# The 16-point part of the Hadamard transform of W2: butterflies on the vector engines, or a second TensorE pass in the feed-forward part

**Trace summary.** One profiled execution on the slowest core, in us unless ns is written; L12 is line 12 of the kernel. 1 busy time (PEld: TensorE's weight loads), 2 busy tenths in 40 slices (PEclk: granted clock), 3 DMA queues, 4 the chain that ended last, 5 costly groups with the idle time before them and its releaser, 6 DMA issues.

```text
span 877.0 us, 10733 instructions
## 1 busy us (share of the span) xinstructions
PE 824.5 (94%) x3597; PEld 648.7 (74%) x3597; DVE 476.1 (54%) x685; ACT 276.0 (31%) x437; POOL 402.1 (46%) x295
## 2 busy tenths in 40 slices
PE   6869799899899788999999999999999999999997
PEld 2438578678678566878888888888888888888885
DVE  5539777887887987644433433433433433433333
ACT  3525456356356244332212212212212211212111
POOL 2331672972972774664343343343343343343232
PEclk9889699999999898999999999999999999999999
DMA  7856522332255435510210200200210210000112
GB/s 202 164 127 121 151 76 39 88 113 53 42 135 128 152 109 150 132 31 1 56 16 1 58 16 0 57 15 0 56 16 0 56 16 0 24 0 0 49 49 96
DMA packets 172476, 56.87 MB, mean 65 GB/s; under 512 B 155148, under 2 KB 155152, under 8 KB 172440
## 3 DMA queue, kind: packets, MB, share of 16 engines
q1 hardware_dynamic: 172440, 56.42, 26.6%
HBM read 43.79 MB, written 12.60 MB: 64 GB/s over the span
## 4 chain that ended last, share of the span: by engine, by line
PE 77%; DVE 11%; SPq 5%; issue 3%; ACT 2%; POOL 1%; DMA 1%; POOLq 0%; DVEq 0%; ACTq 0%
PE bank L533 24%; PE bank L534 24%; PE bank L535 24%; SPq L378 4%; DVE c_tr L351 3%; DVE c_pp L351 3%; PE bank L637 1%; SPq L394 1%; DVE xt L360 1%; PE bank L613 1%; DVE xa L1003 1%; DVE ot L1118 1%; PE bank L666 1%; DMA wmx<-in_L_wmod_dram 1%; POOL h_lo L1382 1%
## 5 line engine op out<-in xcount | busy, mean ns | idle before, releaser
L367 POOL TENSOR_TENSOR x1res<-x1res,ot 128x512 f32<-128x512 f32 x126 | 163.1, 1294 | 197.7 <-DVE ot L1300 187.5
L533 PE MATMUL bank<-h_hi,f_hi 128*128 128x512 f32 x512 | 202.6, 396 | 5.3 <-DVE ot L1118 2.9
L535 PE MATMUL bank<-h_hi,f_lo 128*128 128x512 f32 x512 | 201.9, 394 | 0.0
L534 PE MATMUL bank<-h_lo,f_hi 128*128 128x512 f32 x512 | 201.6, 394 | 0.0
L1300 DVE TENSOR_TENSOR ot<-bank,gb_bc 128x512 f32<-128x512 f32 x128 | 87.9, 691 | 97.2 <-POOL x1res L367 59.4
L1314 DVE TENSOR_TENSOR hid<-bank,gate 128x512 f32<-128x512 f32 x64 | 44.2, 691 | 167.7 <-PE bank L535 166.9
L533 PEld LDWEIGHTS bank<-h_hi,f_hi 128*128 128x128 f32 x512 | 96.7, 189 | 29.0 <-DVE ot L1118 3.3
L535 PEld LDWEIGHTS bank<-h_hi,f_lo 128*128 128x128 f32 x512 | 96.7, 189 | 21.9
L534 PEld LDWEIGHTS bank<-h_lo,f_hi 128*128 128x128 f32 x512 | 96.8, 189 | 21.6
L952 ACT ACTIVATE gate<-bank 128x512 f32<-128x512 f32 x64 | 38.2, 597 | 231.0 <-PE bank L535 231.0
L533 PE MATMUL bank<-f_hi,hd_hi 128*128 128x512 f32 x256 | 100.0, 391 | 0.0
(11 more groups left out here) (154 smaller groups left out, 1271.2 us busy)
## 6 DMA issues: line engine op xcount, KB each, us to landing
fraw<-in_L_ffn_W_dram SPq DMA_DIRECT2D x256, 32.0 KB, 1.9
wmx<-in_L_wmod_dram SPq DMA_DIRECT2D x4, 1024.0 KB, 5.2
c_raw<-in_L_ffn_W_dram SPq DMA_DIRECT2D x64, 64.0 KB, 2.6
w_hadamard_scratch<-c_tr SPq DMA_DIRECT2D x8, 512.0 KB, 3.9
xt<-_attn_hidden_states_dram SPq DMA_DIRECT2D x16, 256.0 KB, 2.8
x_scratch<-xt SPq DMA_DIRECT2D x16, 256.0 KB, 3.2
x1res<-x_scratch SPq DMA_DIRECT2D x4, 1024.0 KB, 6.8
f2raw<-w_hadamard_scratch SPq DMA_DIRECT2D x8, 512.0 KB, 3.7
```

The lines of the kernel that those rows point to most:

```text
L367: eng.tensor_tensor(xr, xr, ot[:, t % 2, :], ALU.add).then_inc(added, 1)
L533: nc.tensor.matmul(o, l_hi, r_hi, start=first, stop=False)
L534: nc.tensor.matmul(o, l_hi, r_lo, start=False, stop=False)
L535: return nc.tensor.matmul(o, l_lo, r_hi, start=False, stop=last)
```

**Old kernel.**

- time, median of 3 runs: 879.48 us (878.06 to 879.95)
- span of the profiled execution: 877.0 us
- TensorE matmul busy: 824.5 us (94%), 3597 matmuls
- VectorE busy: 476.1 us (54%)
- ScalarE busy: 276.0 us (31%)
- GpSimd busy: 402.1 us (46%)

**Task.**

```python
# x: (4, 512, 512); W1, W3: (2048, 512); W2: (512, 2048)
mod = (silu(c) @ wmod).reshape(4, 6, 1, 512)          # shifts, scales and gates ga, gb
h = layernorm(x) * (1 + ca) + sa
x = x + ga * linear_attention(h, q_w, k_w, v_w, o_w)  # elu(.)+1 features, 16 heads of 32
h = layernorm(x) * (1 + cb) + sb
hidden = silu(h @ W1.T) * (h @ W3.T)                  # (4, 512, 2048)
hidden = fwht(hidden)                                 # Hadamard transform over the 2048
x = x + gb * (hidden @ W2.T)
```

**Patch.** The four butterfly steps are gone; a chunk is stored right after the 128-point matmul is evicted. The scratch is laid out `[128, 16, 512]`, so that 128 rows that follow each other in it are 8 values of the inner index times 16 blocks. The 16-point transform of such a tile is one matmul with `had2_r`, the Hadamard matrix's state after four of its seven steps (8 times a 16-point one on the diagonal). It is done in the feed-forward part, per group and for 2 tiles: the raw tile is split in high and low (`f2z_hi`, `f2z_lo`), two matmuls each into PSUM, and the result is split again from PSUM into `f2_hi`, `f2_lo`. For group 0 this goes to the banks of the output after the gate matmuls of its second half, for the others to the transpose banks at batch 3 of the group before. A group's hidden units are now 16 from each of the 16 blocks of 128, so W1 and W3 are gathered by 32 DMAs of 16 KB for each instead of 16 of 32 KB, the pieces still 128 bytes. `f2z_hi` shares its memory with `xt`, so ScalarE waits for the last stores of x1 before it writes it. `gb_bc` moves, and its load waits for all of `xob_ready` in place of the attention matmuls.

```diff
-    w2t_dram = nc.dram_tensor("w2_hadamard_scratch", [NBLK, P, D], F32, kind="Internal").ap()
+    w2t_dram = nc.dram_tensor("w2_hadamard_scratch", [P, NBLK, D], F32, kind="Internal").ap()
...
-        def butterfly(eng, n, s, u):
-            src, dst = (c_tr, c_pp) if s % 2 == 0 else (c_pp, c_tr)
...
             def store_chunk(n):
-                sp.wait_ge(chunk_step, 8 * (n + 1))
+                sp.wait_ge(chunk_evac, 2 * (n + 1))
...
                 for kt in range(KT):
                     for q in range(NQ):
-                        sp.dma_start(blocks_at(fraw[m], q, kt), blocks_of(w_ap, q, kt)).then_inc(ld_f[m], 16)
+                        k0 = P * kt + Q32 * q
+                        rows = w_ap[:, :, k0:k0 + Q32].rearrange("b (v u) i -> u b v i", u=2)
+                        for u in range(2):
+                            p0 = Q32 * q + NBLK * u
+                            sp.dma_start(fraw[m][p0:p0 + NBLK, kt, :].rearrange("b (v i) -> b v i", i=Q32), rows[u]).then_inc(ld_f[m], 16)
...
-            sp.wait_ge(att_full, NB * KT)
+            sp.wait_ge(xob_ready, NB * TT)
             sp.dma_start(gb_bc[:, :, :], g_dram[:, 1, :].partition_broadcast(P)).then_inc(ld_gb, 16)
...
+            def hadamard2(g, banks):
+                pe.wait_ge(z_lo, g + 1)
+                for i in range(GB):
+                    nc.tensor.matmul(banks[i][:, :], had2_r[:, :], f2z_hi[:, i, :], start=True, stop=False)
+                    mm = nc.tensor.matmul(banks[i][:, :], had2_r[:, :], f2z_lo[:, i, :], start=False, stop=True)
+                mm.then_inc(f2_ps, 1)
...
+                        if first and b == 0 and i == 1 and full is gate_full:
+                            pe.wait_ge(had2_ready, 1)
+                            hadamard2(g, out_ps)
+                    if b == NB - 1 and i == 0 and more:
...
+                        hadamard2(g + 1, tr)
...
-            def weight2_to_hi(g):
+            def weight2_raw_hi(g):
                 act.wait_ge(ld_f2, 16 * g + 16)
-                nc.scalar.activation(f2_hi[:, :, :], f2raw[:, :, :], ACT.Copy).then_inc(f2_hi_done, 1)
+                nc.scalar.activation(f2z_hi[:, :, :], f2raw[:, :, :], ACT.Copy).then_inc(z_hi, 1)
+
+            def weight2_to_hi(g, banks):
+                act.wait_ge(f2_ps, g + 1)
+                for i in range(GB):
+                    mm = nc.scalar.activation(f2_hi[:, i, :], banks[i][:, :], ACT.Copy)
+                mm.then_inc(f2_hi_done, 1)
...
                     if b == 0 and i == 0 and first:
-                        weight2_to_hi(g)
+                        for t in range(TT):
+                            act.wait_ge(st_x1[t], 16 * NB)
+                        weight2_raw_hi(g)
+                    if b == NB - 2 and i == 0 and more:
+                        act.wait_ge(f2_ps, g + 1)
+                        weight2_raw_hi(g + 1)
```

More of the change, by code:

```diff
@@ L117, in build @@
         SW = KT * (P + NH)
-        r_s = region(max(3 * SW * 4 + P * 4, NB * TILE))
+        r_s = region(3 * SW * 4 + 2 * P * 4)
         st32 = put("st32", [P, SW], F32, r_s)
@@ L121, in build @@
         st_lo = put("st_lo", [P, SW], F32R, r_s + 2 * SW * 4)
-        gb_bc = put("gb_bc", [P, NB, D], F32, r_s)
+        had2_r = put("had2_r", [P, P], F32R, r_s + 3 * SW * 4 + P * 4)
         r_lin = region(2 * TILE)
@@ L137, in build @@
         gaob = put("gaob", [P, D], F32, r_go)
+        gb_bc = put("gb_bc", [P, NB, D], F32, r_bias)
         gs = put("gs", [NB, D], F32, r_go)
@@ L145, in build @@
         c_lo = put("c_lo", [P, NBLK, DC], F32R, r_c + 3 * CB)
-        c_pp = put("c_pp", [P, NBLK, DC], F32, r_c + 3 * CB)
         ident = new("ident", [P, P])
@@ L186, in build @@
         f2raw = put("f2raw", [P, GB, D], F32, r_c + 2 * CB)
+        f2z_lo = put("f2z_lo", [P, GB, D], F32R, r_c + 2 * CB)
+        f2z_hi = put("f2z_hi", [P, GB, D], F32R, r_xt)
         ftr = put("ftr", [P, KT, GH], F32, r_lin)
@@ L229, in build @@
         ot_ready, gaob_ready, xob_ready, x1_ready = sem("ot_ready"), sem("gaob_ready"), sem("xob_ready"), sem("x1_ready")
-        chunk_tr, chunk_hi, chunk_lo, chunk_step = sem("chunk_tr"), sem("chunk_hi"), sem("chunk_lo"), sem("chunk_step")
+        chunk_tr, chunk_hi, chunk_lo = sem("chunk_tr"), sem("chunk_hi"), sem("chunk_lo")
+        had2_ready, z_hi, z_lo, f2_ps = sem("had2_ready"), sem("z_hi"), sem("z_lo"), sem("f2_ps")
         ld_xh2, ld_gb, ld_x1 = sem("ld_xh2"), sem("ld_gb"), [sem(f"ld_x1_{b}") for b in range(NB)]
@@ L338, in blocks_at @@
             return tile[Q32 * q:Q32 * q + Q32, kt, :].rearrange("j (v i) -> j v i", i=Q32)
-        def butterfly(eng, n, s, u):
[L344 to L347, removed]
-            src, dst = (c_tr, c_pp) if s % 2 == 0 else (c_pp, c_tr)
-            a = src[:, :, :].rearrange("p (n u h) d -> p n u (h d)", u=2, h=1 << s)
-            o = dst[:, :, :].rearrange("p (n u h) d -> p n u (h d)", u=2, h=1 << s)
-            eng.tensor_tensor(o[:, :, u, :], a[:, :, 0, :], a[:, :, 1, :], (ALU.add, ALU.subtract)[u]).then_inc(chunk_step, 1)
         def add_residual(eng, b, t):
@@ L396, in store_chunk @@
             def store_chunk(n):
-                sp.wait_ge(chunk_step, 8 * (n + 1))
-                sp.dma_start(w2t_dram[:, :, n * DC:(n + 1) * DC].rearrange("b p d -> p b d"), c_tr[:, :, :]).then_inc(st_chunk, 16)
+                sp.wait_ge(chunk_evac, 2 * (n + 1))
+                sp.dma_start(w2t_dram[:, :, n * DC:(n + 1) * DC], c_tr[:, :, :]).then_inc(st_chunk, 16)
             def load_xt(b, t):
@@ L421, in load_f, with rows_of @@
                     for q in range(NQ):
-                        sp.dma_start(blocks_at(fraw[m], q, kt), blocks_of(w_ap, q, kt)).then_inc(ld_f[m], 16)
+                        k0 = P * kt + Q32 * q
[3 more added lines that the diff above has]
+                            sp.dma_start(fraw[m][p0:p0 + NBLK, kt, :].rearrange("b (v i) -> b v i", i=Q32), rows[u]).then_inc(ld_f[m], 16)
+            def rows_of(w_ap, g):
+                per = P // NG
+                return w_ap.rearrange("(b p) i -> b p i", p=P)[:, bass.ds(g * per, per), :]
             def load_f_group(g):
                 sp.wait_ge(f_tr, 2 * g - 1)
-                load_f(0, W1[bass.ds(g * GH, GH), :])
+                load_f(0, rows_of(W1, g))
                 sp.wait_ge(f_tr, 2 * g)
-                load_f(1, W3[bass.ds(g * GH, GH), :])
+                load_f(1, rows_of(W3, g))
             def load_f2(g):
-                sp.dma_start(f2raw[:, :, :], w2t_dram[bass.ds(g * GB, GB), :, :].rearrange("b p d -> p b d")).then_inc(ld_f2, 16)
+                rows = w2t_dram.rearrange("p b d -> (p b) d")[bass.ds(g * GB * P, GB * P), :]
+                sp.dma_start(f2raw[:, :, :], rows.rearrange("(i q) d -> q i d", q=P)).then_inc(ld_f2, 16)
             sp.dma_start(cs[:, :], c).then_inc(ld_c, 16)
@@ L469, in _ @@
                 if b == NB - 1:
-                    load_f(0, W1[0:GH, :])
+                    load_f(0, rows_of(W1, 0))
                 if b >= 1:
@@ L480, in _ @@
                 if b == NB - 1:
-                    load_f(1, W3[0:GH, :])
+                    load_f(1, rows_of(W3, 0))
                     sp.wait_ge(kv_full, KT * NB)
@@ L514, in _ @@
             sp.dma_start(x1res[3][:, :, :], x1_of(3)).then_inc(ld_x1[3], 16)
-            sp.wait_ge(f2_ready, 1)
+            sp.wait_ge(f2_ps, 1)
             load_f2(1)
@@ L518, in _ @@
                 load_f_group(g)
-                sp.wait_ge(f2_ready, g)
+                sp.wait_ge(f2_ps, g)
                 load_f2(g)
@@ L738, in _, with ffn @@
             pe.wait_ge(ot_ready, NB * TT - 1)
-            def ffn(g, par, b):
+            def hadamard2(g, banks):
[4 more added lines that the diff above has]
+                mm.then_inc(f2_ps, 1)
+            def ffn(g, par, b, more):
                 n = (g * NB + b) * GB
@@ L756, in ffn @@
                         mm.then_inc(full, 1)
+                        if first and b == 0 and i == 1 and full is gate_full:
+                            pe.wait_ge(had2_ready, 1)
+                            hadamard2(g, out_ps)
+                    if b == NB - 1 and i == 0 and more:
+                        if first:
+                            pe.wait_ge(val_act, act_at[("h2", NB - 1, KT - 1)] + 1)
+                        else:
+                            pe.wait_ge(f2_ready, g + 1)
+                        hadamard2(g + 1, tr)
                     if first and b + 1 < NB:
@@ L771, in _ @@
             for b in range(NB):
-                ffn(0, 0, b)
+                ffn(0, 0, b, True)
             with pe.Fori(1, NG - 1, 2) as g:
@@ L775, in _ @@
                     for b in range(NB):
-                        ffn(g + (1 - par), par, b)
+                        ffn(g + (1 - par), par, b, True)
             for b in range(NB):
-                ffn(NG - 1, 1, b)
+                ffn(NG - 1, 1, b, False)
         @block.scalar
@@ L953, in ffn @@
                     if b == 0 and i == 0 and not first:
```

(46 more changed lines are left out.)

**Estimate beforehand.** TensorE was taken to bound the kernel, without a gap in the feed-forward part and with waits on VectorE in attention. Terms -20 - 2 + 7.3 + 2.5 + 7 = -5.2 us gave 874 us, range 864 to 886.

**After the run.** The edit hardly moved the run time (+0.36%).

| kernel | time, median | ratio to before, 95% interval |
|---|---|---|
| before | 879.84 us (16 runs) | |
| changed | 883.63 us (16 runs) | 1.0036 [1.0026, 1.0046] |

The change made the kernel slower by 0.36%, about 3.2 us. The profiled execution has a span of 882.8 us, against 877.0 us before.

A forecast was written before the change was run, and what follows sets the result against it.

The forecast's parts named there:

- the wait for the first tile: Feed-forward part: the first new matmul needs the raw tile, which waits for the last x1 stores; 2.5 us of wait.
- a wait of 7 us for batch 3's x1: Feed-forward part: 64 smaller weight DMAs delay this load some 12 us; slack takes about half, TensorE waits 7 us.
- The gain: Attention part: without butterflies about 20 of 22.8 us of TensorE waits come back, and fewer gaps give 2 us of clock.
- The matmuls, 7.3 us: Full feed-forward part: 32 new TensorE matmuls at 0.229 us each cost 7.3 us.
- The rival named as the strongest way to a slower kernel: SyncE's queue: small DMAs cost like large, 38 us for 64; TensorE stands 15 us or more; about 886 us; slower 0.24.

**Why the prediction was wrong.**

**The main cause.** Taking the butterflies away was worth 25.2 us (with them left out and nothing in their place the kernel took 855.5 us, ratio 0.9714 [0.9684, 0.9743]). The second pass and what came with it cost 28.3 us (1.0036 less 0.9714, times 880), of which the 32 new matmuls are only 7.3 us at 0.229 us each; the prediction had put 16.8 us for all of it. Most of the rest comes from SyncE's one queue of DMAs. W1 and W3 came in as twice as many DMAs of half the size, which held back the stores and loads behind them, and the split of the first W2 tile waited for the last stores of x1 to land. With the large DMAs put back and the first tile in memory of its own the kernel took 868.7 us (0.9877 [0.9854, 0.9901]), 14.0 us less than the changed one, with the same matmuls (the match of the hidden units to W2's rows is left out in it).

The steps that failed are these: the wait for the first tile was put at 2.5 us and measured 10.9 us, the cost of the small DMAs in the attention part was left out and came to 6.6 us, and a wait of 7 us for batch 3's x1 was added to the first, which in fact covered it. The measured time lies within the stated range of 864 to 886 us all the same, but the kernel got 3.2 us slower where a gain of 5.2 us was forecast.

Point by point:

- **The gain.** I forecast 20 us of waits and 2 us of clock. TensorE's idle time in the attention part fell by 19.4 us without the butterflies, as forecast; its busy time fell by 6.3 us for the same matmuls, and there the 2 us of clock were too few.
- **The matmuls, 7.3 us.** No run isolates them, but the traces bear the rate out: from 400 to 850 us TensorE is busy without a gap in either kernel, with 1964 matmuls before and 1963 in the changed one, 24 of them new. With the large DMAs and the tile in memory of its own the feed-forward part took 561.4 us against 546.1 us without a second pass; of these 15.3 us, 7.3 are the matmuls by rate, 5.5 the wait for the first tile and 1.1 a wait for a hidden tile's low part, and 1.4 are left.
- **The first tile, forecast at 2.5 us.** It was 10.9 us, and this is the term that was mis-sized most. The prediction went by when the x1 stores are issued and gave nothing for their landing. The last of them was issued as TensorE's wait began and took 7.7 us to land, and the two splits took 2.3 us after it. The landing could be read before: the same stores took 7.9 us (median) in the kernel before. SyncE's order adds to it: the stores go out only after the load of `gb_bc`, which waits until 316.7 us for the last residual bias, and after the last chunk's store, which takes 7.3 us. So they left 12.2 us after the feed-forward part's first matmul, against 9.9 us in the kernel before; no run isolates what the order costs. After the 10.9 us TensorE ran from 337.4 to 343.1 us at a granted clock of 0.50, its lower level of 1.2 GHz, by which I estimate another 2.9 us (half of 5.7). With the tile in memory of its own the wait was 3.8 us, near the 2.5.
- **Batch 3's x1, forecast at 7 us.** The issues were forecast well (31 us for 64, 32.07 us measured), and the load was late as forecast, 15 us later against the start of the feed-forward part. Yet nothing waited longer for it, since TensorE stood before it for another reason. Loading it earlier alone gave no difference that can be told from the changed kernel (1.0023 [1.0012, 1.0035], against 1.0036 [1.0026, 1.0046]). With the first tile's wait cut to 3.8 us it came out as a wait of 4.8 us, and only both edits together returned 7.4 us, where alone they returned 2.1 and 1.1 by the medians, with intervals that overlap that of the changed kernel. The sum was wrong to add the two waits: they overlap in time, and the longer one is paid.
- **What the sum left out, 6.6 us.** I priced the small DMAs in the feed-forward part only. The first group's W1 and W3 are loaded in the attention part, and 32 issues instead of 16 stood ahead of two chunk stores. VectorE waited 4.1 and 5.4 us at the next chunks' transposes, TensorE behind it 1.9 and 2.3 us, and then ran 8.8 us at a clock of 0.50. With large DMAs the two stages before the feed-forward part took 95.4 us, as without butterflies 95.3, in place of 101.9.
- **The rival named as the strongest way to a slower kernel** had the small DMAs at the price of the large ones, 0.59 us each, x1 19 us late and TensorE standing 15 us for it, 886 us in all. The time came out near it (883.6 us), its mechanism did not: the small ones took 0.50 us each, and TensorE stood for another tile. Its own terms (7.3, 2.5 and 15 us against 14 and 2 us returned) also make 888 us, not 886.

The costs read in the profiles are 7.3, 10.9 + 2.9 and 6.6 us, 27.7 us together (the 2.9 is an estimate), and the 1.1 us for the hidden tile's low part. The profiled spans of the changed kernel and of the one with neither butterflies nor a second pass differ by 29.5 us (882.8 less 853.3).

A page of the Trainium skill bears on this, "DMA: Bandwidth & Descriptors": its "Rules for kernel authors" advise to join small transfers and say that below 64 KB one pays mostly overhead. The runs agree as far as joining goes: a DMA of 16 KB took SyncE 0.50 us to issue and one of 32 KB 0.59 us, and with W1 and W3 loaded by 32 KB DMAs again the kernel was 11.9 us faster (both kernels with the first tile in memory of its own). The same page says under "Issuing engines are not separate DMA queues" that the time a sequencer takes to issue a DMA is usually small against the DMA itself. Here it wasn't small: 64 issues took 32.07 us, 0.50 us each, where one such DMA landed 1.6 us after its issue (median), and the load behind them left when they were through.

**What to carry to other kernels.**

Work moved from a full engine to another brings its own loads, stores and shared tiles: walk the issuing engine's queue in its new order, in every stage where the new DMAs appear, and count issues, not bytes. Where something waits for a store, price the store's landing, not its issue. Two delays that overlap in time aren't added, and the shorter one is no reason for comfort: mending the longer one alone may return almost nothing, so test them together as well as one by one. A tile placed on one that a store still reads is a wait for that store to land.

**What was not expected of the hardware.**

- The clock took more here than the wait itself. In the changed kernel TensorE was busy 3.95 us of the 6.3 us before 293.6 us, with one wait of 2.3 us in them; from 293.6 to 302.4 us its granted clock was 0.50, the level of 1.2 GHz, and half of these 8.8 us is 4.4 us. Against the kernel without butterflies, whose matmuls in this stage are the same, TensorE's busy time is 3.8 us longer (35.49 against 31.66 us) and its idle time only 0.6 us (2.51 against 1.94 us). The rows of this stretch and its neighbours in the changed kernel (columns: us, busy time and count of TensorE matmul, weight load, VectorE, ScalarE, GpSimd, then granted clock, DMA share, GB/s):

```profile
285.00:287.20 2.20, 2.20 (x11) 1.57 (x9) 0.55 (x1) 0.00 (x0) 2.12 (x2) 1.00 0.99 316
287.30:293.60 6.30, 3.95 (x13) 2.05 (x12) 2.65 (x4) 1.82 (x3) 2.74 (x4) 0.90 0.91 279
293.60:302.40 8.80, 8.63 (x19) 5.27 (x18) 7.33 (x14) 4.78 (x8) 6.11 (x5) 0.50 0.48 149
302.50:313.00 10.50, 10.50 (x52) 8.76 (x51) 7.37 (x8) 3.66 (x5) 8.94 (x6) 1.00 0.01 2
```

- Half the size saved little of the issue. For 16 KB in 128 pieces SyncE took 0.48 to 0.53 us (15.43 to 17.03 us for 32 in a row, over the kernels with small DMAs), for 32 KB in 256 pieces 0.50 to 0.60 us (16.14 us for 32 without butterflies, 18.87 us for 32 and 9.55 us for 16 in the kernel before).
